# Stacking the split queries and keys of two cross-attention stages: rows complete in DRAM, one load a side and half, later loads held for the maxima rows

**Profile.** How to read it: one execution, slowest core, us unless ns; L and a number is a source line. 1 busy time by engine, 2 the same in 40 slices (tenths; PEclk the granted TensorE clock), 3 DMA queues, 4 the chain that set the end, 5 groups by cost and what they waited for, 6 DMA issues and landing times. The chain is left out here.

```text
span 1442.3 us, 20605 instructions
## 1 busy us (share of the span) xinstructions
PE 1108.4 (77%) x6671; PEld 814.2 (56%) x6674; DVE 1013.3 (70%) x2638; ACT 655.5 (45%) x1496; POOL 640.3 (44%) x776
## 2 busy tenths in 40 slices
PE   3773489999999589999646757446776747799997
PEld 3561356767776467888534434324443446588886
DVE  3547737666667698998757654556665469999987
ACT  1334556666665243444424542242554634344453
POOL 1211127667767576666332105512110058566664
PEclk9886789999999799999859998757988959899999
DMA  4160000000000011111044200045422011101102
GB/s 143 45 220 0 30 1 1 1 1 1 1 1 1 1 37 52 44 51 45 15 120 112 68 2 0 0 97 90 80 63 45 2 59 52 37 30 52 37 30 66
DMA packets 45660, 62.62 MB, mean 43 GB/s; under 512 B 9027, under 2 KB 27280, under 8 KB 45511
## 3 DMA queue, kind: packets, MB, share of 16 engines
q1 hardware_dynamic: 44215, 61.07, 16.0%
q10 hardware_dynamic: 1344, 0.30, 0.1%
HBM read 53.17 MB, written 7.88 MB: 42 GB/s over the span
## 5 line engine op out<-in xcount | busy, mean ns | idle before, releaser
L1238 POOL CAST e_h_high<-e_h 128x512 fp32r<-128x512 f32 x288 | 255.7, 918 | 155.8 <-ACT e_h L1413 153.1
L1304 DVE TENSOR_TENSOR e_h_low<-e_h,e_h_high 128x512 fp32r<-128x512 f32 x288 | 253.9, 938 | 21.8 <-POOL e_h_high L1238 14.0
L2055 ACT ACTIVATE L_prob<-bank 128x512 f32<-128x512 f32 x192 | 111.4, 601 | 112.3 <-PE bank L2189 104.5
L1974 DVE TENSOR_REDUCE L_nmax<-bank 128x2 f32<-128x512 f32 x192 | 124.7, 682 | 53.3 <-PE bank L2173 52.9
L1413 ACT ACTIVATE e_h<-bank,w_L_b 128x512 f32<-128x512 f32 x160 | 108.7, 691 | 116.4 <-PE bank L1437 116.3
L1022 ACT ACTIVATE ca_prob<-ca_sm,ca_mx 128x128 f32<-128x128 f32 (+1 forms) x256 | 113.6, 448 | 58.1 <-DVE ca_mx L950 58.0
L894 POOL TENSOR_SCALAR ca_prob<-ca_prob,ca_rden 128x128 f32<-128x128 f32 x128 | 77.6, 606 | 105.7 <-DVE ca_rden L960 105.7
L1413 ACT ACTIVATE e_h<-bank 128x512 f32<-128x512 f32 x128 | 76.1, 600 | 101.7 <-PE bank L1437 94.3
L895 POOL TENSOR_SCALAR ca_prob<-ca_prob,ca_rden 128x256 f32<-128x256 f32 x128 | 118.4, 925 | 0.0
L1435 PE MATMUL bank<-e_x_high,e_first_high 128*128 128x512 f32 x288 | 115.0, 399 | 1.9 <-ACT e_h L1413 1.9
L1436 PE MATMUL bank<-e_x_low,e_first_high 128*128 128x512 f32 x288 | 114.5, 397 | 0.0
(11 more groups left out here) (356 smaller groups left out, 2418.2 us busy)
## 6 DMA issues: line engine op xcount, KB each, us to landing
e_gate_row<-e_gate_rows SPq DMA_DIRECT2D x64, 256.0 KB, 3.1
L_parts_of_pairs<-L_parts SPq DMA_DIRECT2D x48, 128.0 KB, 2.1
e_raw<-in_L_W SPq DMA_DIRECT2D x20, 256.0 KB, 4.0
L_qs<-L_parts_of_pairs SPq DMA_DIRECT2D x16, 192.0 KB, 4.1
L_ks<-L_parts_of_pairs SPq DMA_DIRECT2D x16, 192.0 KB, 4.5
e_raw<-in_L_up_w SPq DMA_DIRECT2D x8, 256.0 KB, 6.6
e_raw<-in_L_down_w SPq DMA_DIRECT2D x8, 256.0 KB, 6.8
L_qs<-L_parts_of_pairs SPq DMA_DIRECT2D x16, 128.0 KB, 4.1
```

What stands on the lines that cost most here:

```text
L1238: nc.gpsimd.tensor_copy(h_high[n % 2][:, c, :], h[n % 2][:, c, :]).then_inc(high_r, 1)
L1304: nc.vector.tensor_tensor(h_low[n % 2][:, c, :], h[n % 2][:, c, :], as_f32(h_high[n % 2][:, c, :]), ALU.subtract).then_inc(low_r, 1)
L1974: nc.vector.tensor_reduce(nmax[s % 2][:, 2 * h:2 * h + 2], k.bank[BS[(s * H + h) % 3]][:].rearrange("p (t l) -> p t l", t=2), AX.X, ALU.ma ...
```

**Starting point.**

- median of 3 runs: 1445.39 us (1443.58 to 1447.01)
- the profiled execution: 1444.08 us, span 1442.3 us
- PE / DVE / ACT / POOL busy: 77% / 70% / 45% / 44% of the span
- 8-head stage, first to last scores: about 751 to 850 us
- 16-head stage, first to last scores: about 972 to 1151 us
- PE waiting for maxima rows (`L_nT_a`, `L_nT_b`) in both, lines 2189: 12.4 + 28.6 us
- PE waiting for stack rows, line 2173: 9.4 us

**Task.**

```python
    qh = (q @ Wq.T + bq).reshape(B, Qlen, N_HEADS, HEAD_DIM).transpose(0, 2, 1, 3)
    kh = (k @ Wk.T + bk).reshape(B, Klen, N_HEADS, HEAD_DIM).transpose(0, 2, 1, 3)
    vh = (v @ Wv.T + bv).reshape(B, Klen, N_HEADS, HEAD_DIM).transpose(0, 2, 1, 3)
    score = jnp.einsum('bhqd,bhkd->bhqk', qh, kh) / np.sqrt(HEAD_DIM).astype(np.float32)
    score = jnp.where(kv_mask[:, None, None, :], score, jnp.float32(-10000.0))
    attn = jax.nn.softmax(score, axis=-1)
    out = jnp.einsum('bhqk,bhkd->bhqd', attn, vh)
    out = out.transpose(0, 2, 1, 3).reshape(B, Qlen, D_MODEL)
    return out @ Wo.T + bo
```

**Modification.** The stores to DRAM now write each part once for each slot that it fills, so that DRAM holds the complete stacked rows of a side: six stores a side and pair, where there were three. A half of the heads of one side is then one load. Two orders are new: SyncE waits, ahead of a pair's loads, for maxima rows of the sequence that is running (pair 1 for the first half's rows of sequence 0; the second half of every pair from 1 on for the second half's rows of an even sequence), and the weights of the four experts are loaded two at a time after the stores of pairs 2 and 3, after a wait for the second half's rows of an odd sequence.

```diff
-    RUNS = (0, 0, 3), (3, 0, 2), (5, 0, 1)
-    RUNS = RUNS, tuple((slot, 3 - c, c) for slot, _, c in RUNS)
+    SLOTS = (0, 0, 0, 1, 1, 2), (0, 1, 2, 0, 1, 0)
...
-    WRITES = 6 + 1 + (1 if masked else 0)
-    parts_in_dram = nc.dram_tensor(f"{tag}_parts_of_pairs", [B // 2, 3, P // 4, 2, 4, 2 * L], BF16).ap()
+    COPIES = tuple(sum(side.count(n) for side in SLOTS) for n in range(3))
+    WRITES = 2 + 1 + (1 if masked else 0)
+    rows_in_dram = nc.dram_tensor(f"{tag}_rows_of_pairs", [B // 2, 2, R, 2 * HL], BF16).ap()
...
+        def rows_out(eng, m, n):
+            for side in range(2):
+                for j in range(6):
+                    if SLOTS[side][j] == n:
+                        dst = rows_in_dram[m, side, j * D:(j + 1) * D, :].rearrange("d (h c) -> (d h) c", h=H)
+                        eng.dma_start(dst, parts[m % 2][:, n, side, :, :].rearrange("p b t -> p (b t)")).then_inc(parts_out[n], 16)
+
         def rows_in(eng, m, half):
-            r = m % RING
+            r, cols = m % RING, slice(half * HL, (half + 1) * HL)
             for side in range(2):
-                rows_of_side(eng, m, half, side)
-
-        def rows_of_side(eng, m, half, side):
-            r, mine = m % RING, slice(half * H // 8, (half + 1) * H // 8)
-            for slot, first, count in RUNS[side]:
-                dst = (qs, ks)[side][r][slot * D:(slot + count) * D, :].rearrange("r (g c) -> r g c", g=H // 4)
-                src = parts_in_dram[m, first:first + count, :, side].rearrange("n (d g) h c -> (n d) g (h c)", d=D)
-                eng.dma_start(dst[:, mine, :], src[:, mine, :]).then_inc((stacked, stacked_b)[half][r], 16)
+                eng.dma_start((qs, ks)[side][r][0:R, cols], rows_in_dram[m, side, :, cols]).then_inc((stacked, stacked_b)[half][r], 16)
...
                     for n in range(3):
                         for b in (2 * m, 2 * m + 1):
                             low_is_here(sp, b) if n == 2 else sp.wait_ge(part_r[n], b + 1)
-                        for side in range(2):
-                            sp.dma_start(parts_in_dram[m, (n, 2 - n)[side], :, side], parts[m % 2][:, n, side, :, :].rearrange("p b t -> p (b t)")).then_inc(parts_out[n], 16)
+                        rows_out(sp, m, n)
+                    if m >= 2 and masked:
+                        sp.wait_ge(nrow[1][1], (m - 1) * 16 * T2)
+                        load_expert(k, sp, "e3", 2 * m - 4)
+                        load_expert(k, sp, "e3", 2 * m - 3)
+                    if m == 1:
+                        sp.wait_ge(nrow[0][0], 16 * T2)
                     own_rows(m)
                     for n in range(3):
-                        sp.wait_ge(parts_out[n], 32 * (m + 1))
-                    for half in range(2):
-                        rows_in(sp, m, half)
+                        sp.wait_ge(parts_out[n], COPIES[n] * 16 * (m + 1))
+                    rows_in(sp, m, 0)
+                    if m >= 1:
+                        sp.wait_ge(nrow[1][0], m * 16 * T2)
+                    rows_in(sp, m, 1)
...
                     if s in STACKED:
                         to_stack(STACKED[s])
-                    if masked and 1 <= s <= len(k.raw["e3"]):
-                        load_expert(k, sp, "e3", s - 1)
```

More of the change, by code:

```diff
@@ L2009, in high @@
                     if b >= 4:
-                        act.wait_ge(parts_out[2], 32 * (b // 2 - 1))
-                        act.wait_ge(parts_out[1], 32 * (b // 2 - 1))
-                        act.wait_ge(parts_out[0], 32 * (b // 2 - 1))
+                        act.wait_ge(parts_out[2], COPIES[2] * 16 * (b // 2 - 1))
+                        act.wait_ge(parts_out[1], COPIES[1] * 16 * (b // 2 - 1))
+                        act.wait_ge(parts_out[0], COPIES[0] * 16 * (b // 2 - 1))
                     nc.scalar.copy(parts[b // 2 % 2][:, 0, :, b % 2, :], pair(qk[b % 2])).then_inc(part_r[0], 1)
@@ L2161, in _ @@
                             if h == HB and s % 2 == 0:
-                                pe.wait_ge(stacked_b[s // 2 % RING], (s // 2 // RING + 1) * 16 * 6)
+                                pe.wait_ge(stacked_b[s // 2 % RING], (s // 2 // RING + 1) * 16 * 2)
                             if h == 0 and s % 2 == 0:
```

**Effect.** Faster: a run takes 2.5% less time than it did.

The changed kernel takes 1408.76 us (median of 4 runs, 1407.57 to 1409.64) where the kernel before takes 1444.95 us (median of 4): a ratio of 0.9749, 95% interval 0.9729 to 0.9769, some 36 us less. The prediction was 1420 us with 1409 to 1434 as its range, so the way was right, and the gain was put 11 us too small, just enough for the time to lie under the range.

What follows compares the result with a forecast made beforehand. TensorE's second passes were taken to wait for maxima rows behind bulk loads on busy DMA engines. Terms: -27 (16-head stage) - 3 (8-head stage) + 5 (stage starts) = -25 us, giving 1420 us, range 1409 to 1434.

Steps and rivals of the forecast that it cites:

- the two waits of 11.01 and 10.73 us: 16-head stage, later second passes: TensorE's waits for maxima rows, forecast to fall to about 1 us each.
- those of 6.75 and 3.46 us: 16-head stage, first second pass: TensorE's waits for maxima rows, forecast to fall to about 3 us together.
- The rival way to a slower kernel: 16-head stage: second halves arrive after scores are due, 8 us a pair, about 1460 us; chance of slower 0.05.
- +5 us for both: Start of both stages: twelve stores for six cost +3.9 us a stage, less about 1.5 for fewer load issues.
- 27 us were forecast: 16-head stage: gain from shorter waits for maxima rows, 31.95 - 5 = 27 us.
- the 3.98 us: 8-head stage: TensorE's one such wait for maxima rows, of which the forecast gained 3 us.

**Why the prediction was right in its mechanism and too small in its size.**

**The main cause.** The gain comes from the two waits that hold back bulk loads of the stack (pair 1's until the first maxima rows of sequence 0 are in, and from pair 1 on each pair's second half until the second-half rows of the sequence then in work are in). TensorE's second pass (the transposed scores) needs those rows, and they no longer stand behind a whole stack of 1.5 MB and the weights: its waits for them fell from 41.0 to 9.5 us over both stages. With only these two waits taken out of the changed kernel it took 1438.65 us (0.9945 of before); with the whole change 1408.76 us (0.9749); with the stores and loads of before under the new order 1418.81 us (0.9811); with the new stores and loads in the old order 1443.19 us (0.9975). So the two waits together are worth about 28 us on top of everything else (0.9945 to 0.9749 of 1447 us), and the complete rows in DRAM about 9 us on top of the waits (0.9811 to 0.9749), but only 0.25% by themselves. Moving the expert weights is worth nothing beside the waits (with the weights put back 1410.08 us, 0.9747) and about 0.3% without them (0.9975 to 0.9945). What each of the two waits gives by itself was not tested.

**Right: what bounded the stage, and that held-back loads would not become the new wait.** The prediction read the long waits as small transfers behind a backlog, on DMA engines 85% busy, and let the two waits of 11.01 and 10.73 us fall to about 1 us each, those of 6.75 and 3.46 us to 3 together. Of the long ones nothing is left in the 16-head stage's trace, and the other two are 0.54 and 2.60 us. The rival way to a slower kernel, second halves arriving after their scores are due, did not happen: pair 2's second half is issued 8.7 us behind the first, and no wait for stack rows came up beyond the first scores of each stage (9.4 us before, 9.7 after).

**The term that was mis-sized: "+5 us for both" starts.** The forecast let the first stack of each stage come 2.5 us later: 3.9 us for twice as many stores, less about 1.5 for fewer load issues. Both parts were off. Twelve stores of the 16-head stage took 5.84 us to issue, 1.9 more than six and not 3.9: about 0.3 us of the 3.93 were waits for the parts, and a store of the new shape is issued in less time than one of the old. The issue times of the stores of pair 0 (ns, shortest/median/longest), before and after:

```profile
L1814 SPq DMA_DIRECT2D L_parts_of_pairs<-L_parts x6: 517/574/603, 953.2 to 956.5; - x6
```

```profile
L1785 SPq DMA_DIRECT2D L_rows_of_pairs<-L_parts x12: 356/453/464, 948.7 to 954.1; - x12
```

Why one store is issued faster was not tested. And the stack came quicker in the 16-head stage. SyncE's first load and TensorE's first scores of the 16-head stage, before:

```profile
958.76 1.05 SPq L1790 DMA_DIRECT2D L_qs<-L_parts_of_pairs  x3
```

```profile
971.91 1.03 PE L2173 MATMUL bank<-L_ks,L_qs 128*128 128x256 bf16 x4 [5.90 <-DMA L_ks<-L_parts_of_pairs]
```

and after:

```profile
956.03 0.32 SPq L1790 DMA_DIRECT2D L_qs<-L_rows_of_pairs  x1
```

```profile
965.62 1.03 PE L2178 MATMUL bank<-L_ks,L_qs 128*128 128x256 bf16 x4 [5.24 <-DMA L_ks<-L_rows_of_pairs]
```

13.15 us from issue to scores became 9.59, a gain of 3.6 us and not 1.5; in the 8-head stage 6.22 became 6.03, so next to nothing. In sum the start of the 8-head stage lost 1.5 us and that of the 16-head stage gained 1.5: nothing instead of +5.

**Smaller misses, and luck.** For the 16-head stage behind its first scores 27 us were forecast and 30.4 came: the waits left over are 0.54 + 2.60 us there instead of 5, and a term was put at nothing that the forecast did not name, TensorE's clock. Between its first scores and its last addition the granted clock rose from 0.90 to 0.96 and TensorE's busy time for the same matmuls fell from 132.1 to 129.2 us (behind each long wait the first two took 0.61 us where 0.39 is usual). The 8-head stage gave 1.1 us behind its first scores and not 3, since new waits of 1.12 and 1.44 us stand where the 3.98 us were. Another 4.5 us of the difference between the two profiled executions lie ahead of the first changed instruction. Four other kernels with the same code up to there ran it 0.4, 1.4, 1.9 and 2.4 us faster than that execution of the kernel before, so much of this is spread between executions; what sets it was not tested, nor how much of it is in the medians. So of the 11 us by which the gain was put too small, 5 are the starts and about 3.4 the 16-head stage, less 1.9 for the 8-head stage; the largest of the others, these 4.5 us, has to do with no step of the forecast. The time lies 0.2 us under the stated range, far less than this spread.

**Why the stack came quicker in the 16-head stage only.** This is argued from counts; no run changes a load's shape alone. Before, a side and half of that stage came as three loads of 24, 16 and 8 rows; now it is one of 48 rows. The DMA records of pair 2 in the 16-head stage (SyncE's queue, 4-byte packets are completion counts):

```
before: 384 stack packets of 4,096 bytes, mean 0.450 us; 214 completion packets
new stores and loads, old order: 192 stack packets of 8,192 bytes, mean about 0.84 us; 134 completion packets
weights (before): 512 packets of 2,048 bytes, mean 0.162 us
```

214 is 3 + 3 for the two small row loads, 4 x 16 for the weights and 4 x (12 + 16 + 8) for the stack, so the three loads ran on 12, 16 and 8 engines; 134 fits 16 for every one of the four. The Trainium skill's page "DMA: Bandwidth & Descriptors", section "Why a DMA increments its semaphore by 16 and not by 1", says that a transfer uses the largest number of engines up to 16 that divides the slowest dimension of both its sides, and the lowest-numbered ones; the counts here agree with the numbers of engines, and no record here shows which engines they were. If they were the lowest ones, the fullest engine had 8 packets a side and half before, 4 x 8 x 0.45 = 14.4 us a pair, against 4 x 3 x 0.84 = 10.1 us in the new shape (an estimate). In the 8-head stage the three loads had 48, 32 and 16 rows, and the counts fit 16 engines for each (pair 3 before: 227 completion packets, 12 x 16 for the stack, 3 for the small row load, 2 x 16 for the last two stores); there the new shape brought next to nothing.

**What to carry to other kernels.**

A small transfer that the critical engine waits for can come as late as the bulk issued ahead of it: look at what the issuing queues sent in the ten microseconds before, and hold bulk that has slack behind the small transfer's completion. Better bulk loads alone can lengthen a wait: with the new loads in the old order the wait in the first second pass grew from 6.75 to 10.70 us, as fewer loads were issued in less time and more of the bulk lay ahead of the rows. And an issue time per store, read from a stretch with waits in it and from stores of another shape, must not be multiplied.

**What the runs showed of the hardware.**

Maxima rows are issued by ScalarE and bulk by SyncE, on different queues, and yet the rows were held up for many microseconds. Before the change the second-half rows of sequence 2 were issued at 1034.85 us, and their first 256-byte packet ran at 1044.60 and the last at 1048.52, while SyncE's 4,096-byte and 2,048-byte packets, of loads issued from 1029.97 us on, kept running all the time. In the changed kernel the same rows were issued at 1020.85 us and ran between 1023.45 and 1023.98. The rows are 48 packets, with three completion packets for each of the two transfers, which fits three engines with sixteen packets of rows each. The Trainium skill's page "DMA: Bandwidth & Descriptors", section "Queues, rings and completion order", has each engine take turns between queues, packet by packet, where a packet is typically 9 to 17 descriptors. No record here shows how many of the trace's packets make up one of those. If each were one descriptor, a bulk packet would be 9 to 17 times the 0.45 us measured, 4 to 8 us (an estimate), and a wait of 9.75 us would be one or two of them; if each stood by itself, the rows should have begun within a microsecond or so. So this trace neither bears the rule out nor contradicts it. Whether taking turns in long stretches, descriptors made in order of issue, or the writes into the stack's 48 partitions held the rows up, no run here separates.
